# A decoder layer with windowed attention and routed experts: whole-array matmuls, smaller weight pieces, two loads from another queue, and a new order on VectorE and ScalarE

## The chip, the cores and the metric

The kernel runs on all 8 cores of one Trainium2 chip, one batch element per core, with no traffic between the cores. The metric is the time of one execution in microseconds on the device, of the slowest core. Shown are the median of three runs and one profiled execution.

## What is computed

For each of 8 sequences of 2048 rows and 1024 columns, the reference computes, cut to what matters:

```python
q, k, v = x @ Wq + bq, x @ Wk + bk, x @ Wv + bv      # 16 query heads, 4 key/value heads, 64 wide
q, k = rope(q), rope(k)
mask = (abs(i - j) <= 256) | is_global[i] | is_global[j]   # 4 global positions
a = softmax(q @ k.T / 8 + where(mask, 0, -inf)) @ v
x = layernorm(x + a @ Wo + bo)
w, sel = top_k(x @ gate_w.T, 2); w = softmax(w)      # 8 experts, each 1024 x 1024
x = layernorm(x + sum(w[e] * (x @ expert_w[e].T) for e in sel))
```

## The kernel before

The program is written out engine by engine (`sync_program` L473, `gpsimd_program` L554, `tensor_program` L674, `scalar_program` L1059, `vector_program` L1218); every wait is a semaphore written by hand, so the order of the work is the order of the code. On each core it goes through four stages.

**Setup (to about 74 us).** x and the attention weights are loaded, keys, values and the queries of the first chunk of 512 rows are made, and the rows of the four global positions are prepared.

**Attention (74 to 326 us).** A loop of `NSTEP` = 32 steps. Step i takes a pair of row tiles k = i // 4 and a group of heads j = i % 4. A step has up to five units u of key tiles (`units_of`). Unit 1 pairs the two outermost key tiles, both of which need an edge mask; units 2 and 3 have one masked block each, units 0 and 4 none. For a unit, TensorE makes the scores in one of two PSUM tiles (`scores`, L770), ScalarE takes the exponential into `ES` (`score_exp`, L1073), GpSimd multiplies the masked blocks (L618), and TensorE makes P·V and the sums of the rows (`pv`, L792 and L797). `pv_globals` (L809) adds the keys at the global positions. ScalarE then inverts the sums by a logarithm and an exponential (`denominators`, L1087 and L1089), and VectorE multiplies P·V by the inverse (`divide`, L1439). P·V of step i+1 waits for the division of step i, since it uses the same PSUM.

Between these, each step holds a piece of other work that goes through two further PSUM banks `wb` in turns (`work_turns`): half an output projection of a row tile (`project`), the gate (`gate`) in even steps or the transposes (`row_tile_transposes`) in odd steps, scores of the global keys (`global_keys`) in some, and the queries of a later chunk (`queries`). Apart from the first chunk's queries, all of these were split by `by_columns` (L734): each 128 × 128 weight tile is loaded as two halves of 64 columns, and two matmuls run side by side. VectorE adds the residual to a projection (L1445), takes the statistics of the row tile (`x1_variance`, L1450 and L1452), copies the gate's results and chooses (`gate_choice`, L1497), copies the transposed columns (`columns_copy`, L1485), and does the division of the previous step behind those two copies. In even steps from 4 to 26, and in a few later ones, GpSimd adds the bias of the output projection to a row tile of x behind the mask of unit 1 (`add_bo`, L600).

In steps 2, 5, 8, 11, 14 and 21 GpSimd's queue also gets a DMA that reads one expert's fp32 weights (4 MB) from HBM and writes them back to HBM as bf16 (`expert_convert`, L564), in pieces of at most `PIECE` bytes of the source. In steps 17 and 27 experts 0 and 1 are loaded straight into SBUF in the same way (L559). SyncE's queue carries the rows of x in (L498) and the finished rows `x1s` out (L520).

**Routing (326 to 361 us).** The last two row tiles are projected and normalised, then VectorE works out the rank of each token in its expert and the tables for the gathers. The converted experts 2 to 7 are loaded by SyncE's queue into the places of buffers that the attention no longer needs:

```python
for ex in range(2, 5):
    converted_load(ex)

e.wait_ge(s_x1p, 4)
e.wait_ge(s_ix, 1)
for i in range(4):
    e.wait_ge(s_rg[i], 16)
for ex in range(5, 8):
    converted_load(ex)
```

**Experts (361 to 549 us).** 39 tiles of 128 gathered rows. GpSimd gathers (L642), TensorE transposes (L1026) and multiplies (L1052), ScalarE copies the result into one of two buffers `YB` (`results`, L1183), and SyncE's queue stores it (L536). From tile 2 on, ScalarE waits for the store of the tile two before. Then the rows are gathered back, added and normalised.

## Time and profile before

| | |
|---|---|
| median of 3 runs | 549.09 us (547.55 to 550.08) |
| profiled execution | 550.93 us, span of its slowest core (core 4) 549.1 us |
| spans of the eight cores | 531.5 to 549.1 us |
| TensorE busy on core 4 | 453.1 us, 5493 matmuls and as many weight loads |
| VectorE, ScalarE, GpSimd busy | 325.3, 264.6, 264.3 us |
| DMA | 27347 packets, 91.83 MB |
| instruction packets (queue 8) | 46, 0.75 MB |

In the rows, PE is TensorE's matmuls, PEld its weight loads, DVE VectorE, ACT ScalarE, POOL GpSimd and SP SyncE; a q behind a name is the engine's queue of DMA issues. A row of a timeline gives the start in microseconds from the start of the span, the duration, the engine, the line of the kernel, and the tiles written and read; the bracket gives the idle time before it and what ended it ("issue": nothing that the profile shows). The shape behind a tile name is the part of the array used: `128*64` is a half, `128*128` the whole. In a view of DMA queues the last number of a queue is its share of the time of 16 engines, and a row of issues gives the KB of each and the median time from issue to landing.

### The profile page before, as it was taken

The numbers are of one execution on the slowest core, as the hardware profiler recorded it, in microseconds if no ns is written. First come the engines' busy times: TensorE is split into PE (matmuls) and PEld (weight loads), VectorE is DVE, ScalarE is ACT, GpSimd is POOL, SyncE is SP. The second block draws the span as 40 slices with busy tenths as digits, with TensorE's granted clock in tenths as the row PEclk, the third lists the DMA queues.
The fourth block names the chain that finished last, engine by engine and source line by source line (L and its number), as shares of the span: only waits on it lengthen the run. The fifth ranks groups of instructions, "written<-read, shape, count | busy, mean of one in ns | idle before, by whom it ended". The sixth has DMA issues, their size and how long they took to land.

```text
span 549.1 us, 13566 instructions; the slowest of 8 cores (531.5 to 549.1 us)
## 1 busy us (share of the span) xinstructions
PE 453.1 (83%) x5493; PEld 250.6 (46%) x5493; DVE 325.3 (59%) x680; ACT 264.6 (48%) x382; POOL 264.3 (48%) x226
## 2 busy tenths in 40 slices
PE   0999977998979999998997875367599999999950
PEld 0755743554435555554554443333255555555520
DVE  8387855565646877775564658711011467676786
ACT  0143166775747777776776622000122255455562
POOL 8201026576738677677778450042023455554221
PEclk9999899898989999999998998569599999999995
DMA  8999827797959597539414529169445588888774
GB/s 143 177 190 192 161 80 93 85 121 133 107 105 126 128 133 148 142 78 178 151 61 95 138 93 382 63 197 365 166 134 173 174 250 286 268 263 267 240 248 154
DMA packets 27347, 91.83 MB, mean 167 GB/s; under 512 B 3408, under 2 KB 4052, under 8 KB 26392
## 3 DMA queue, kind: packets, MB, share of 16 engines
q0 software_dynamic: 12304, 44.87, 44.1%
q1 hardware_dynamic: 12824, 39.02, 20.2%
q10 hardware_dynamic: 2160, 7.08, 4.1%
q8 instruction: 46, 0.75, 0.6%
q14 instruction: 13, 0.11, 0.1%
HBM read 94.38 MB, written 35.39 MB: 236 GB/s over the span
## 4 chain that ended last, share of the span: by engine, by line
PE 65%; DVE 13%; DMA 10%; issue 5%; POOL 3%; ACT 3%; POOLq 0%; DVEq 0%; ACTq 0%
PE mp L1052 23%; PE wb L734 15%; PE pv L792 6%; PE sp L770 5%; DMA ys<-YB 5%; DMA XB<-xfm 3%; DVE RL L1450 3%; PE mp_t L1026 3%; PE pv L797 3%; PE wb L741 2%; POOL ES L618 2%; PE wb L697 1%; DVE AT L1439 1%; ACT ES L1073 1%; PE pv L809 1%
## 5 line engine op out<-in xcount | busy, mean ns | idle before, releaser
L618 POOL TENSOR_TENSOR ES<-ES,CB 128x512 bf16<-128x512 bf16 (+1 forms) x88 | 124.6, 1434 | 128.5 <-ACT ES L1073 128.5
L1073 ACT ACTIVATE ES<-sp 128x1024 bf16<-128x1024 f32 (+1 forms) x152 | 145.7, 999 | 59.7 <-PE sp L770 59.7
L1052 PE MATMUL mp<-EW,XGT 128*128 x608 | 141.4, 387 | 10.8 <-ACT YB L1183 10.8
L1183 ACT CAST YB<-mp 128x1024 bf16<-128x1024 f32 x38 | 38.4, 1012 | 125.7 <-PE mp L1052 109.0
L1052 PEld LDWEIGHTS mp<-EW,XGT 128*128 128x128 bf16 x608 | 58.9, 99 | 76.9 <-issue 16.1
L642 POOL DMA_INDIRECT XG<-x1s,RI x39 | 37.1, 951 | 94.7 <-PE mp_t L1026 65.4
L1687 DVE COPY XGT<-mp_t 128x1024 bf16<-128x1024 bf16 x39 | 27.0, 692 | 92.8 <-PE mp_t L1026 92.7
L792 PE MATMUL pv<-ES,VB 128*32 128x256 bf16 (+1 forms) x1408 | 52.7, 259 | 11.3 <-DVE AT L1439 6.8
L770 PE MATMUL sp<-QP,KB 64*128 64x512 bf16 (+1 forms) x352 | 55.3, 350 | 5.9 <-issue 3.4
L734 PE MATMUL wb<-WO,AT 128*64 128x512 bf16 x448 | 55.8, 392 | 0.8 <-issue 0.7
L1445 DVE TENSOR_TENSOR XP<-wb,XR 128x512 f32<-128x512 f32 x28 | 19.3, 691 | 61.9 <-PE wb L734 61.9
L734 PE MATMUL wb<-XB,WQ 128*64 128x512 bf16 x384 | 48.8, 399 | 1.1
L797 PE MATMUL pv<-ES,CB 128*32 128x256 bf16 (+1 forms) x704 | 44.7, 258 | 3.4 <-issue 3.4
L600 POOL TENSOR_TENSOR XR<-XR,BOB 128x512 f32<-128x512 f32 x32 | 45.3, 1437 | 1.5 <-DMA XR<-xstd 1.5
L792 PEld LDWEIGHTS pv<-ES,VB 128*32 128x32 bf16 x1408 | 32.3, 97 | 23.4 <-DVE AT L1439 13.4
L734 PEld LDWEIGHTS wb<-WO,AT 128*64 128x64 bf16 x448 | 23.4, 112 | 28.1 <-issue 11.8
L659 POOL DMA_INDIRECT AT<-ys,RI x14 | 17.6, 1258 | 35.4 <-DMA ys<-YB 28.6
L770 PEld LDWEIGHTS sp<-QP,KB 64*128 64x128 bf16 x352 | 17.1, 93 | 37.2 <-issue 31.9
L734 PEld LDWEIGHTS wb<-XB,WQ 128*64 128x64 bf16 x384 | 21.5, 115 | 21.2 <-issue 3.3
L1026 PE MATMUL mp_t<-CB,XG 128*128 128x128 bf16 x312 | 24.4, 224 | 7.3 <-DMA XG<-x1s,RI 7.3
L1026 PEld LDWEIGHTS mp_t<-CB,XG 128*128 128x128 bf16 x312 | 21.3, 100 | 16.1 <-DMA XG<-x1s,RI 7.4
L1439 DVE TENSOR_TENSOR AT<-pv,LR 128x512 bf16<-128x512 f32 x32 | 21.7, 677 | 9.0 <-ACT LR L1089 9.0
(210 smaller groups left out, 603.9 us busy)
## 6 DMA issues: line engine op xcount, KB each, us to landing
ewb<-ewt POOLq DMA_DIRECT2D x6, 2048.0 KB, 22.7
EW<-ewb SPq DMA_DIRECT2D x6, 2048.0 KB, 16.3
ys<-YB SPq DMA_DIRECT2D x38, 256.0 KB, 3.6
XR<-xstd SPq DMA_DIRECT2D x16, 512.0 KB, 5.9
out<-ZA ACTq DMA_DIRECT2D x12, 512.0 KB, 3.7
XB<-xfm POOLq DMA_DIRECT2D x8, 512.0 KB, 22.7
EW<-ewt POOLq DMA_DIRECT2D x2, 2048.0 KB, 17.4
x1s<-AT SPq DMA_DIRECT2D x14, 256.0 KB, 4.4
```

The lines of the kernel that those rows point to most:

```text
L600: e.tensor_tensor(XR[r][:, cols], XR[r][:, cols], BOB[:, cols], ALU.add).then_inc(s_xb, 1)
L618: e.tensor_tensor(v, v, bc(CB[:, mask:mask + 1], mdims), ALU.mult).then_inc(s_mask, 1)
L642: e.indirect_dma_start(XG[a % 4][:], None, x1_d[:, :], IndirectOffsetOnAxis(ap=RI[:, R_ID + a:R_ID + a + 1], axis=0)).then_inc(s_rg[a % 4] ...
L734: m = e.matmul(out[h], weights[:, h], moving, start=start, stop=stop)
L770: m = e.matmul(bc(sp[b][:, o:o + 1], [[256, 2], [1, 128 * nq]]), KB[64 * s:64 * (s + 1), kt:kt + 128], bc(QP[c][64 * s:64 * (s + 1), q:q + ...
L792: e.matmul(pv_b[0][32 * h:32 * (h + 1), q:q + 128 * nq], VB[:, v:v + 32], ES[:, w:w + 128 * nq], start=(u == 0 and half == 0), stop=False)
L797: e.matmul(pv_b[1][32 * h:32 * (h + 1), q:q + 128 * nq], CB[:, B_ONES:B_ONES + 32], ES[:, w:w + 128 * nq], start=(u == 0), stop=False)
L1026: i = e.transpose(mp_t[a % 2][:, 128 * ci:128 * (ci + 1)], XG[a % 4][:, 128 * ci:128 * (ci + 1)], ident)
L1052: i = e.matmul(mp[a % 2][:, 512 * half:512 * (half + 1)], XGT[a % 2][:, 128 * ci:128 * (ci + 1)], EW[:, DynSlice(v + (1024 * ci + 512 * ha ...
L1073: e.activation(dst, src, AF.Exp, scale=0.125).then_inc(s_sr[n % 2], 1)
L1183: e.copy(YB[a % 2][:], mp[a % 2][:]).then_inc(s_yr, 1)
L1439: e.tensor_tensor(at_tiles(i), bc(pv_b[0][:, 0:1], [[256, 2], [128, 2], [1, 128]]), bc(LR[i % 2][:, 0:1], [[0, 2], [128, 2], [1, 128]]), A ...
```

## The change

1. `by_columns` is gone: queries, projections, global keys, gate and transposes use the whole array, with half as many instructions. 448 pairs of 512-column matmuls, 104 pairs of the gate and 112 pairs of transposes become one instruction each.
2. `PIECE` goes from 8192 to 2048 bytes for the six conversions and the two direct loads, and the late loads get a `max_dma_last_dim` of 4096 bytes (a row of 16 KB went in one piece before).
3. Load 5 waits only for the last sums of the projections. Loads 6 and 7 are issued from ScalarE, ahead of its expert results, with the waits that loads 5 to 7 had.
4. The division of step i moves from the start of VectorE's step i+1, behind gate choice and copy, into step i, behind the projection's residual and ahead of the statistics. ScalarE does the fifth exponential of the next step behind `denominators` instead of ahead of it.
5. Unit 1's mask is two multiplications of 4 × 128 columns instead of one over 1024.
6. In the first step `pv_globals` waits for the first half of the global rows (`s_vgo`), and for the rest only in step 2.

```diff
-PIECE = 8192
+PIECE = 2048
+LOAD_PIECE = 4096
...
-            e.dma_start(EW[:, EWS * ex:EWS * (ex + 1)], eb_d[ex - 2, :, :]).then_inc(s_ew[ex], 16)
+            e.dma_start(EW[:, EWS * ex:EWS * (ex + 1)], eb_d[ex - 2, :, :],
+                        max_dma_last_dim=LOAD_PIECE).then_inc(s_ew[ex], 16)
...
-
         e.wait_ge(s_x1p, 4)
-        e.wait_ge(s_ix, 1)
-        for i in range(4):
-            e.wait_ge(s_rg[i], 16)
-        for ex in range(5, 8):
-            converted_load(ex)
+        converted_load(5)
...
-                i = by_columns(wk_b[b][:, 0:8], XT[t % 2][:, 128 * ci:128 * (ci + 1)],
-                               GWS[:, 8 * ci:8 * (ci + 1)], ci == 0, ci == NC - 1)
+                i = e.matmul(wk_b[b][:, 0:8], XT[t % 2][:, 128 * ci:128 * (ci + 1)],
+                             GWS[:, 8 * ci:8 * (ci + 1)], start=(ci == 0), stop=(ci == NC - 1))
...
             if i == 0:
+                e.wait_ge(s_vgo, 2)
+            if i == 2:
                 b, turn = TURN["xpv",]
                 e.wait_ge(s_wr[b], turn + 1)
...
-                for u in range(1 if i > 0 else 2, UNITS[i + 1]):
+                for u in range(1 if i > 0 else 2, 4):
                     score_exp(i + 1, u)
             denominators(i)
+            if i + 1 < NSTEP and UNITS[i + 1] > 4:
+                score_exp(i + 1, 4)
...
+        e.wait_ge(s_x1p, 4)
+        e.wait_ge(s_ix, 1)
+        for i in range(4):
+            e.wait_ge(s_rg[i], 16)
+        for ex in range(6, 8):
+            e.wait_ge(s_eb[ex - 2], 16)
+            e.dma_start(EW[:, EWS * ex:EWS * (ex + 1)], eb_d[ex - 2, :, :],
+                        max_dma_last_dim=LOAD_PIECE).then_inc(s_ew[ex], 16)
...
-        k.then_inc(s_wr[b], 1)
+            k.then_inc(s_wr[b] if g == 3 else s_vgo, 1)
...
-            if i > 0:
-                divide(i - 1)
...
                 projected(*projection_at(i))
+            divide(i)
             if var is not None:
                 x1_variance(var)
```

How the order moves, first on VectorE in an even step of the attention, before (L1445 the residual of a projection, L1450 and L1452 the statistics, L1497 to L1480 gate results and choice, L1439 the division):

```order
L1445 TENSOR_TENSOR XP_63<-wb,XR_68 128x512 [waits x_row_plus_bo,work_full0]
L1450 BN_STATS RL<-XP_64 128x6 [waits work_read1,work_read0]
L1450 BN_STATS RL<-XP_64 128x6
L1452 BN_AGGR RL<-RL 128x2 [waits vector_steps]
L1497 COPY RL<-wb 128x8 [waits work_full1]
L1478 MAX RL<-RL 128x8 [waits work_read1]
L1480 MAX_INDEX RU<-RL 128x8 [waits vector_steps]
L1439 TENSOR_TENSOR AT<-pv,LR_95 128x2x2x128 [waits denominator_inverse]
```

and the same place after (L1440, L1445 and L1447, L1492 to L1475, L1434):

```order
L1440 TENSOR_TENSOR XP_63<-wb,XR_68 128x512 [waits x_row_plus_bo,work_full0]
L1434 TENSOR_TENSOR AT<-pv,LR_95 128x2x2x128 [waits denominator_inverse]
L1445 BN_STATS RL<-XP_64 128x6 [waits work_read1,work_read0]
L1445 BN_STATS RL<-XP_64 128x6
L1447 BN_AGGR RL<-RL 128x2 [waits vector_steps]
L1492 COPY RL<-wb 128x8 [waits work_full1]
L1473 MAX RL<-RL 128x8 [waits work_read1]
L1475 MAX_INDEX RU<-RL 128x8 [waits vector_steps]
```

The division went ahead of three instructions of statistics and three of the choice. In odd steps it went ahead of the copy of the transposed columns.

Second, SyncE's queue between attention and experts, before (L502 the late loads, L536 the stores of expert results):

```order
L502 DMA EW<-ewb 128x8192 [waits pv_full,expert_converted0,score_full1,score_full0]
L502 DMA EW<-ewb 128x8192 [waits expert_converted1]
L502 DMA EW<-ewb 128x8192 [waits expert_converted2]
L502 DMA EW<-ewb 128x8192 [waits rows_gathered2,rows_gathered1,rows_gathered3,rows_gathered0,expert_converted3,index_psum_full,x1_tail_half_sums]
L502 DMA EW<-ewb 128x8192 [waits expert_converted4]
L502 DMA EW<-ewb 128x8192 [waits expert_converted5]
L536 DMA ys<-YB_86 128x1024 [waits expert_psum_read]
```

and after:

```order
L504 DMA EW<-ewb 128x4x2048 [waits pv_full,expert_converted0,score_full1,score_full0]
L504 DMA EW<-ewb 128x4x2048 [waits expert_converted1]
L504 DMA EW<-ewb 128x4x2048 [waits expert_converted2]
L504 DMA EW<-ewb 128x4x2048 [waits expert_converted3,x1_tail_half_sums]
L534 DMA ys<-YB_86 128x1024 [waits expert_psum_read]
```

Two loads left this queue, and the fourth lost its wait for the gathers. They stand on ScalarE now, between the gate's exponential (L1162) and the first copy of an expert result (L1178):

```order
L1162 ACTIVATE RF<-RF 128x16 [waits gate_difference]
L1170 DMA EW<-ewb 128x4x2048 [waits rows_gathered2,rows_gathered1,rows_gathered3,rows_gathered0,expert_converted4,index_psum_full,x1_tail_half_sums]
L1170 DMA EW<-ewb 128x4x2048 [waits expert_converted5]
L1178 CAST YB_86<-mp 128x1024 [waits expert_psum_full]
L1178 CAST YB_87<-mp 128x1024 [waits expert_psum_full]
L1178 CAST YB_86<-mp 128x1024 [waits expert_rows_stored0,expert_psum_full]
```

The copies of tiles 0 and 1 are behind the two issues, and from tile 2 on they wait for stores as before.

Third, GpSimd in an even step with bias rows, before (L618 the masks, L600 the bias):

```order
L618 TENSOR_TENSOR ES<-ES,CB 128x1024 [waits score_read1]
L600 TENSOR_TENSOR XR_69<-XR_69,BOB 128x512 [waits x_row_landed1]
L600 TENSOR_TENSOR XR_69<-XR_69,BOB 128x512
L618 TENSOR_TENSOR ES<-ES,CB 128x4x128 [waits score_read0]
L618 TENSOR_TENSOR ES<-ES,CB 128x4x128 [waits score_read1]
```

and after, with a conversion ahead of it (L562, L610, L598):

```order
L562 DMA ewb<-ewt 2048x512
L610 TENSOR_TENSOR ES<-ES,CB 128x4x128 [waits score_read1] x2
L598 TENSOR_TENSOR XR_69<-XR_69,BOB 128x512 [waits x_row_landed1]
L598 TENSOR_TENSOR XR_69<-XR_69,BOB 128x512
L610 TENSOR_TENSOR ES<-ES,CB 128x4x128 [waits score_read0]
L610 TENSOR_TENSOR ES<-ES,CB 128x4x128 [waits score_read1]
```

One mask became two, ahead of the bias and the other two masks; the conversion was one of 512 × 2048 elements before.

## Rows read from the trace of the kernel before

**Rows 1.** All cores: span and mean granted TensorE clock.
```profile
core 0: 531.5 us, clock 0.942
...
core 4: 549.1 us, clock 0.933
```

**Rows 2.** Windows of core 4: stretch, its us, each engine's busy us (instructions), granted clock, DMA share, GB/s.
```profile
74.00:326.00 252.00, 225.06 (x3889) 121.73 (x3878) 158.34 (x317) 171.57 (x244) 171.53 (x126) 0.97 0.63 112
...
391.00:529.00 138.00, 137.79 (x822) 70.10 (x823) 74.99 (x109) 58.18 (x83) 58.94 (x58) 0.98 0.69 220
```

**Rows 3.** Timeline of PE, core 4: start, us, what, idle before; first and last stall.
```profile
94.74 0.29 PE L797 MATMUL pv<-ES,CB 128*32 128x256 bf16 x3 [3.38 <-issue]
...
97.02 3.23 PE L734 MATMUL wb<-XB,WQ 128*64 128x512 bf16 x16
...
256.98 0.29 PE L792 MATMUL pv<-ES,VB 128*32 128x256 bf16 x2 [1.89 <-issue]
```

**Rows 4.** DMA queues, core 4, 91.3 to 94.8 us: packets, MB, share of 16 engines.
```profile
q0 software_dynamic: 88, 0.36, 92.9%
q8 instruction: 1, 0.02, 3.7%
```

**Rows 5.** DMA, core 4, 107 to 129 us (last: KB each, us to landing).
```profile
q0 software_dynamic: 520, 2.08, 82.3%
...
XR<-xstd SPq DMA_DIRECT2D x2, 512.0 KB, 9.5
```

**Rows 6.** DMA, core 4, 231 to 242 us.
```profile
q1 hardware_dynamic: 288, 0.79, 20.0%
...
XR<-xstd SPq DMA_DIRECT2D x1, 512.0 KB, 3.5
```

**Rows 7.** Timeline of SyncE's queue, core 4, the late loads.
```profile
364.35 1.27 SPq L502 DMA_DIRECT2D EW<-ewb  x3
```

**Rows 8.** Timeline of ScalarE, core 4, expert results.
```profile
389.96 1.93 ACT L1183 CAST YB<-mp 128x1024 bf16<-128x1024 f32 x2 [16.70 <-DMA ys<-YB]
```

**Rows 9.** Timeline of PE, core 4, experts 3 and 4.
```profile
376.39 3.62 PE L1052 MATMUL mp<-EW,XGT 128*128 x16
...
391.21 6.31 PE L1052 MATMUL mp<-EW,XGT 128*128 x16 [10.76 <-ACT YB L1183]
```

**Rows 10.** Timeline of PE, core 4, halves of the array (128*64).
```profile
226.46 0.42 PE L734 MATMUL wb<-GWS,XT 128*64 128x8 bf16 x16
227.00 1.92 PE L734 MATMUL wb<-XB,WQ 128*64 128x512 bf16 x16
```

**Rows 11.** Timeline of PE, core 4, whole array (128*128).
```profile
331.09 0.34 PE L982 MATMUL mp_g<-GWS,XT 128*128 128x8 bf16 x8
331.30 1.89 PE L958 MATMUL mp<-WO,AT 128*128 128x512 bf16 x8
```

**Rows 12.** Waits of core 4, 284 to 326 us: who waited for whom, us, times, longest.
```profile
PE pv L792 <- DVE AT L1439: 6.3, 5, 2.7
```

**Rows 13.** Timeline of GpSimd and PE, core 4, a step with bias rows.
```profile
230.38 2.13 POOL L618 TENSOR_TENSOR ES<-ES,CB 128x1024 bf16<-128x1024 bf16 x1 [3.25 <-ACT ES L1073]
...
235.43 2.27 POOL L618 TENSOR_TENSOR ES<-ES,CB 128x512 bf16<-128x512 bf16 x2
...
237.80 0.39 PE L792 MATMUL pv<-ES,VB 128*32 128x256 bf16 x8
```

**Rows 14.** Waits of core 4, 100 to 275 us.
```profile
PEld wb L734 <- DVE XT L1485: 1.3, 4, 0.3
```

**Rows 15.** Timeline of PE, core 4, first step.
```profile
77.78 0.38 PE L809 MATMUL pv<-EGM,VGZ 64*128 64x256 bf16 x3 [1.50 <-DVE VGZ L1432]
```

**Rows 16.** Timeline of GpSimd, core 4, the first conversion.
```profile
83.36 0.69 POOL L564 DMA_DIRECT2D ewb<-ewt  x1
```

**Rows 17.** Groups by form of core 4: busy us, mean ns.
```profile
L618 POOL TENSOR_TENSOR ES<-ES,CB 128x512 bf16<-128x512 bf16 x64 | 74.1, 1174 | 74.4 <-ACT ES L1073 74.4
...
L618 POOL TENSOR_TENSOR ES<-ES,CB 128x1024 bf16<-128x1024 bf16 x24 | 51.0, 2126 | 54.1 <-ACT ES L1073 54.1
```

More of the change, by code:

```diff
@@ L105, in masks_before @@
 def masks_before(i, u):
-    return sum(bool(masked_blocks(a // 4, b)) for a in range(i + 1) for b in range(UNITS[a]) if (a, b) < (i, u))
+    return sum(len(masked_blocks(a // 4, b)) for a in range(i + 1) for b in range(UNITS[a]) if (a, b) < (i, u))
 def bank_uses(i, b):
@@ L376, in build_program @@
     s_vgz = sem("global_rows_ready")
+    s_vgo = sem("own_global_sums_ready")
     s_egm = sem("global_key_exp_masked")
@@ L729, in late_values @@
                 values(qc, h)
-        def by_columns(out, weights, moving, start, stop):
-            for s in range(2):
-                h = slice(64 * s, 64 * (s + 1))
-                m = e.matmul(out[h], weights[:, h], moving, start=start, stop=stop)
-            return m
         def queries(c, p):
@@ L739, in queries @@
             for ci in range(NC):
-                if c == 0:
-                    i = e.matmul(wk_b[b][:, 0:512], pair_weights(p, ci),
-                                 chunk_columns(c, ci), start=(ci == 0), stop=(ci == NC - 1))
-                else:
-                    i = by_columns(wk_b[b][:, 0:512], pair_weights(p, ci), chunk_columns(c, ci),
-                                   ci == 0, ci == NC - 1)
+                i = e.matmul(wk_b[b][:, 0:512], pair_weights(p, ci), chunk_columns(c, ci),
+                             start=(ci == 0), stop=(ci == NC - 1))
             i.then_inc(s_wf[b], 1)
@@ L781, in pv @@
             if masked_blocks(k, u):
-                e.wait_ge(s_mask, masks_before(i, u) + 1)
+                e.wait_ge(s_mask, masks_before(i, u) + len(masked_blocks(k, u)))
             else:
@@ L816, in global_keys @@
                 query_ready(c, p)
-                i = by_columns(wk_b[b][:, 0:512], KGZ[:, 128 * p:128 * (p + 1)], QP[c][:, 512 * p:512 * (p + 1)],
-                               p == 4 * k, p == 4 * k + 3)
+                i = e.matmul(wk_b[b][:, 0:512], KGZ[:, 128 * p:128 * (p + 1)], QP[c][:, 512 * p:512 * (p + 1)],
+                             start=(p == 4 * k), stop=(p == 4 * k + 3))
             i.then_inc(s_wf[b], 1)
@@ L826, in project @@
             for ci in range(NC):
-                i = by_columns(wk_b[b][:, 0:512], AT[:, 1024 * t + 128 * ci:1024 * t + 128 * (ci + 1)],
-                               WO[:, 1024 * ci + 512 * half:1024 * ci + 512 * (half + 1)],
-                               ci == 0, ci == NC - 1)
+                i = e.matmul(wk_b[b][:, 0:512], AT[:, 1024 * t + 128 * ci:1024 * t + 128 * (ci + 1)],
+                             WO[:, 1024 * ci + 512 * half:1024 * ci + 512 * (half + 1)],
+                             start=(ci == 0), stop=(ci == NC - 1))
             i.then_inc(s_wf[b], 1)
@@ L835, in row_tile_transposes @@
             for ci in range(NC):
-                for s in range(2):
-                    j = 1024 * t + 128 * ci + 64 * s
-                    i = e.transpose(wt_b[b][64 * s:64 * (s + 1), 128 * ci:128 * (ci + 1)], AT[:, j:j + 64], ident)
+                j = 1024 * t + 128 * ci
+                i = e.transpose(wt_b[b][:, 128 * ci:128 * (ci + 1)], AT[:, j:j + 128], ident)
             i.then_inc(s_wf[b], 1)
```

17 lines of the change are left out of this document (5 added, 12 removed).

## The prediction, made before the changed kernel was run

> **What bounds the kernel now.** I read the table of cores first. They run one program and differ by 17.6 us [rows 1], so the slowest carries stalls that the fastest lacks. The windows split core 4's span: in the attention stage (74 to 326 us) TensorE is busy 225.06 of 252 us, in the expert stage (391 to 529) 137.79 of 138 [rows 2]. TensorE bounds both; what can be gained is where it idles and, with little to give, its own work. The routing chain between the stages is VectorE's, and the change leaves it alone.
>
> The timeline of TensorE shows the idle time. First, six stalls that no engine released ("issue"), between 91 and 257 us: 3.38, 2.35, 0.71, 3.38, 1.04 and 1.89 us, 12.75 in all; the first and the last stand in [rows 3]. In the first, the only traffic beside the weight conversion is one instruction packet [rows 4]: TensorE had run out of program, and the packet stood behind conversion packets. All six lie inside conversions. Core 0 has only 1.74 us of this kind, which is most of why it is faster. A stall costs twice, since the granted clock then falls from 2.4 to 1.2 GHz: eight query matmul pairs took 3.23 us [rows 3] where they take 1.92 [rows 10].
>
> Second, the start of expert tile 4: TensorE idles 10.76 us and its next 16 matmuls take 6.31 us at the low clock, against 3.62 [rows 9]. The row names ScalarE, but ScalarE itself sat 16.70 us waiting for the store of tile 0's result [rows 8]. That store was put on SyncE's queue at 369.4, behind three 2 MB loads issued at 364.35 [rows 7]. Third, waits for the division before P·V, 6.3 us after 284 us [rows 12].
>
> **The change, part by part**, against the profiled execution's own 550.93 us (span 549.1).
>
> 1. *Late loads.* Load 5 no longer waits for the routing and goes at 334 us, under that chain; 6 and 7 go on ScalarE's queue, so stores on SyncE's queue have no load ahead of them. ScalarE has nothing else to do until tile 0 is ready at 368.3, so its new waits hold up nobody. A store then shares the engines with 4 KB packets in turn; it has from 369.4 to the end of tile 2 at about 376. Gain 10.76 + (6.31 − 3.62) = **−13.4**. What is late next is tile 6's load, 4 MB from 364.4, at the 362 GB/s or so of that stretch about 12 us, needed 22 us later.
>
> 2. *Conversions in 2 KB pieces.* A packet now takes 82.3% of 16 × 22 us over 520, 557 ns [rows 5]. While conversions run, a 512 KB row load lands after 9.5 us, without them after 3.5 [rows 5, 6]: other queues take turns with these packets. What a quarter packet costs the trace doesn't show: at least 122 ns as the packets of [rows 6] (20.0% of 16 × 11 us over 288), at most 557. I take 557/4 = 139, since the packets are bound by bytes, so a turn is a quarter as long. Fetches came up to 3.4 us too late after waiting several turns; at a quarter nearly all come in time. I keep 1.5 us: **−11.2**, bounds 0 and −12.75. Three of the stalls led to a low clock, about 1.5 us each (3.23 − 1.92, and 3.52 − 1.92 for a projection at 157.9): **−4.5**, bounds 0 and −4.8. The conversion itself keeps some 18 us and is not waited for. GpSimd's issue is 0.69 us for 512 pieces [rows 16]; fourfold it would be 2.1 us more, six times, under its idle time before the next mask. I take 0, bound +4.
>
> The Trainium skill, "DMA: Bandwidth & Descriptors", section "Queues, rings and completion order", says that an engine changes queue only after a whole packet of descriptors, typically 9 to 17. By it and the row's 557 ns a turn is 5 to 9 us now and an estimated 1.3 to 2.4 after, the same cure; but if the software queue packs more small descriptors into a turn, term 2 is nothing (rival A).
>
> 3. *Division ahead of statistics*, and ScalarE's logarithm ahead of the fifth exponential. The division no longer stands behind statistics, gate choice and copy (about 2.5 us). Of 6.3 us [rows 12] I take **−4.5**: the masks and the projection's PSUM bank are late next, by up to 1 us each. The low clock after the 1.49 us wait at 293 goes too: **−1.0**. Before 284 us the queries cover this wait.
>
> 4. *Whole array.* Halves run in pairs, so a group of eight 512-column products takes 1.92 us in halves [rows 10] and 1.89 whole [rows 11]: 56 such groups or part groups × 0.03 = 1.6. The gate gains more, as it is bound by its many short instructions: start to next start 0.54 us in halves [rows 10], 0.21 whole [rows 11], 13 × 0.33 = 4.3, of which the late steps hide some. Fourteen transposes lie between 0 and 0.33 each, nearer 0. Together **−4.8**, bounds −2 and −9.
>
> 5. *First step.* P·V with global keys waits for 6 of 12 products instead of all: **−1.5** [rows 15].
>
> 6. *Short masks.* 24 masks of 2126 ns become two of 1174 [rows 17]: 24 × 0.22 us on GpSimd. In steps with bias rows it has no slack: the second mask ends at 235.43 + 2.27 = 237.70, its P·V starts at 237.80 [rows 13]. Six of the twelve early ones are tight (the other six have a global-key group ahead of them, 0.9 us): 6 × 0.22, and they give back some of term 4: **+2.0**, bounds 0 and +5.
>
> 7. *The new wait.* The division now stands ahead of the transposed columns' copy. In the four steps with global keys the queries already wait for that copy, 1.3 us in all [rows 14]; the division adds 0.68 us ahead of it, of which the copy's own wait for the transposes takes back some 0.2: 4 × 0.45 = **+1.8**, bounds 0 and +2.7.
>
> Sum: −13.4 − 11.2 − 4.5 − 5.5 − 4.8 − 1.5 + 2.0 + 1.8 = −37.1, so 513.8 us. The median of the runs is 1.8 us below the profiled time: **512.0 us**. Core 0 checks it: without its 1.74, some 14 of late loads and terms 3 to 7 (8) it is at 508 of span, and slow cores start the stage 2 us later.
>
> **Rivals.** *A: the pieces don't help.* The fetches wait for as many bytes as before, or for HBM. For: no row shows small packets in this queue. Against: row loads interleave with conversions. Terms of 2 fall away: 512.0 + 15.7 = **527.7**.
>
> *B: the stores still wait*, since all queues share the 16 engines, which are full at 365 to 389 us. Stores landing only with the 4 MB, about 17 us after 364.4 at the pace of the 6 MB (25.5 us to 389.9), hold tile 4 for 2 us and perhaps the clock: **515**. The skill's "Trainium Kernel Development and Optimization", Key Constraints, says that issuing from several engines saves issue time only; by it this is the case.
>
> *C: small packets are dear, and it is slower.* Six conversions and two loads pass GpSimd's one queue, 128 packets each per engine, from 83.4 us [rows 16]. The eighth, expert 1, is wanted at about 331: that holds up to 242 ns a packet. From 279 ns on it lands where tile 1 starts today (368.6) and the whole gain is gone; at 320 ns it lands at 411 and the kernel takes about **580**. For: an upper bound of 557. Against: packets of other queues at 122, half that threshold.
>
> *D: the change does less than it says*: GpSimd's tight steps and the new wait eat terms 3 and 4 wholly (+8): **520**.
>
> **How the numbers follow.** Forecast 0.62, A 0.16, B 0.06, C 0.04, D 0.12. Forecast, B and D lie within 504 (terms 6 and 7 nothing, all stalls gone) and 523. To leave out only 2 in 10 the range reaches over A: **503 to 530**. A measurement of this kernel tells about 0.5%, 2.7 us, from no change. Slower comes from C and a piece for unseen costs of GpSimd's issue: 0.05; same 0.02; faster **0.93**.
>
> **What would show it.** TensorE's idle before tile 4 under 1 us; row loads during conversions landing within 5 us; no "issue" wait above 0.5 us; all cores within 8 us; P·V waiting for the division under 1 us after 284; new waits for the copy in four steps. It is wrong if issue stalls stay (A), or if weight loads 0 and 1 land after 331 us (C).

## The result, and the profile after

The changed kernel takes **526.93 us** (median of four executions, 522.08 to 531.56), against 548.32 us (546.82 to 550.08) for the kernel before on the same chip. The ratio is 0.9579, with a 95% interval from 0.9503 to 0.9656. Faster was right, and the range held. The number I gave, 512.0, was 15 us too low; the time is all but that of rival A (527.7), partly by chance, as the last part shows. Executions in which the cores of one die took over 1% longer at a lower clock, or which took over 1.5% more than the fastest of their kernel, are left out of all ratios and of all times below; so run 6 is read on cores 4 to 7 of its profile, and run 9 has two executions. A ratio is estimated from several executions of both kernels, and is not exactly the quotient of the two medians given.

The profiled execution took 522.08 us (before: 550.93). Its table of cores:

```profile
core 1: 520.3 us, clock 0.953
core 2: 508.9 us, clock 0.957
...
core 7: 519.3 us, clock 0.956
```

The cores still differ, by 11.4 us against 17.6 [rows 1]. Core 2 has no stall of over 0.5 us for instructions and is at 508.9. My cross-check had put core 0 at 508; it is at 512.1, with 0.6 us of stalls. The slowest, core 1, shows what is missing. Its timeline of TensorE, from the one long stall on (start, duration, what, in brackets the idle time before and its releaser):

```profile
117.21 0.37 PE L779 MATMUL pv<-ES,CB 128*32 128x256 bf16 x1 [5.04 <-issue]
...
120.18 3.13 PE L811 MATMUL wb<-WO,AT 128*128 128x512 bf16 x8
```

Its windows around that (stretch, its length, busy us with instructions of PE, PEld, DVE, ACT and POOL, granted clock, DMA share, GB/s), and the DMA queues during the stall, from 112.1 to 117.1 us (packets, MB, share of 16 engines):

```profile
112.00:117.00 5.00, 0.17 (x7) 0.00 (x0) 1.51 (x3) 0.84 (x1) 3.37 (x3) 0.89 1.04 143
117.00:120.00 3.00, 2.79 (x32) 1.43 (x31) 0.00 (x0) 0.56 (x1) 0.00 (x0) 0.50 1.08 159
120.00:123.00 3.00, 3.00 (x10) 0.99 (x8) 0.00 (x0) 2.07 (x4) 1.15 (x1) 0.55 1.01 110
```
```profile
q0 software_dynamic: 429, 0.44, 86.2%
q1 hardware_dynamic: 71, 0.27, 16.6%
q8 instruction: 1, 0.02, 1.1%
```

This is the picture of [rows 3, 4] again, and larger: TensorE is out of program for 5.04 us (longest before on core 4: 3.38) while the instruction queue moves one packet and the weight conversion fills the engines. Then the clock is at its lower level (0.50 is 1.2 GHz), and eight long products take 3.13 us in place of 1.90. The small pieces did not cure it.

The packet also tells when the stall ends. In narrower windows of the same view it starts at about 114.7 us and has landed at 115.7; TensorE goes on at 117.21, 1.55 us later. This is so in every case: the fourteen profiled executions (the two kernels and the twelve runs below) hold 279 "issue" waits of over 0.5 us on TensorE between 60 and 330 us, and each of them ends 0.9 to 1.6 us after an instruction packet of that core has landed, a packet that mostly takes about 1 us to move. So these waits are for instructions. When a packet was asked for is not in the trace: on core 4 before, the first stall begins at 91.36 us, its packet starts at 91.5 and takes 2.1 us. That the packets are late because of the conversions rests on runs 7 and 11 below.

Two stretches of the same core show what they are like, 83 to 105 us and 105 to 127 us (the last line: KB each, us to landing):

```profile
q0 software_dynamic: 2322, 2.36, 104.1%
```
```profile
q0 software_dynamic: 1803, 1.83, 81.4%
q1 hardware_dynamic: 144, 0.52, 8.1%
...
XR<-xstd SPq DMA_DIRECT2D x1, 512.0 KB, 13.9
```

A packet takes 104.1% of 16 × 22 us over 2322, 158 ns, near the 139 I assumed. With a share over 100%, the times of packets overlap, so 158 ns is not the time of one packet by itself. But a row load during this conversion lands after 13.9 us, where before it was 9.5 on core 4 [rows 5]. Over all row loads, the medians of the eight cores are 5.7 to 7.3 us, before 5.5 to 6.3. The packets became shorter, the wait did not.

The late loads are as foreseen. First SyncE's queue and the instructions on the experts' weights (duration least, median, most; first and last start), then ScalarE and TensorE around tile 4:

```profile
311.30 8.68 SPq L504 DMA_DIRECT2D EW<-ewb  x4
```
```profile
L1035 PE MATMUL mp<-EW,XGT x608: 379/379/634, 348.8 to 497.6; 128*128 x152
...
L1170 ACTq DMA_DIRECT2D EW<-ewb x2: 379/448/517, 350.1 to 350.6; - x2
```
```profile
363.87 1.01 ACT L1178 CAST YB<-mp 128x1024 bf16<-128x1024 f32 x1 [5.20 <-DMA ys<-YB]
...
371.02 1.01 ACT L1178 CAST YB<-mp 128x1024 bf16<-128x1024 f32 x1 [3.44 <-DMA ys<-YB]
```
```profile
374.79 2.32 PE L1035 MATMUL mp<-EW,XGT 128*128 x10
376.95 0.61 PE L1009 MATMUL mp_t<-CB,XG 128*128 128x128 bf16 x8
377.40 3.62 PE L1035 MATMUL mp<-EW,XGT 128*128 x16
```

Four loads leave SyncE's queue by 320 us, two go from ScalarE's at 350, and ScalarE waits 5.20 us for a store at most, where it waited 16.70 [rows 8]. TensorE has no idle time and no 6.31 us group there any more [rows 9]; the longest wait before tile 4 on any core is 1.02 us.

The waits of core 1 from 250 to 306 us hold no row for the division [rows 12]; GpSimd's masks are what is late now (waiting engine and line, for whom, us in total, times, longest):

```profile
PE pv L774 <- POOL ES L610: 3.0, 5, 0.8
...
PE sp L752 <- ACT ES L1056: 2.1, 5, 0.6
```

The wait for the columns' copy, 100 to 275 us [rows 14], and the gate on the whole array in a late step [rows 10, 11]:

```profile
PE wb L726 <- DVE XT L1480: 0.5, 3, 0.2
```
```profile
293.40 0.36 PE L831 MATMUL wb<-GWS,XT 128*128 128x8 bf16 x8
293.93 1.90 PE L811 MATMUL wb<-WO,AT 128*128 128x512 bf16 x8 [0.17 <-DVE XP L1440]
```

**A measure for all runs.** For each core I took two stretches from the rows by tile: *attention*, from the first P·V product (L774) to the last product of the last projection (L941), and *experts*, from the first to the last product with the experts' weights (L1035 and L1027); and from TensorE's timeline the sum of its "issue" waits of over 0.5 us within attention. Attention against stalls is close to a straight line over the eight cores of a kernel: 241.2 us + 1.35 us for each us of stall before, 235.7 + 1.28 after. The first number is attention without stalls; the slope says that a stall costs itself and about 0.3 us of low clock. In the other kernels the slope lies between 0.8 and 1.9, and the standard error of the first number between 0.4 and 2.3 us (0.1 in run 11), so one or two us in the column "without stalls" cannot be told apart. Means over the eight cores of each profiled execution:

| kernel | stalls | attention | without stalls | experts | wait for division | for masks |
|---|---|---|---|---|---|---|
| before | 7.7 | 251.6 | 241.2 | 165.9 | 6.8 | 1.0 |
| the change | 3.3 | 239.8 | 235.7 | 152.4 | 0.4 | 4.2 |
| pieces of 8 KB | 1.4 | 238.7 | 236.0 | 152.7 | 0.4 | 4.5 |
| loads back | 4.3 | 240.8 | 235.9 | 166.4 | 0.4 | 3.7 |
| halves back | 9.6 | 249.8 | 237.1 | 152.6 | 0.3 | 3.7 |
| long halves | 6.9 | 245.7 | 237.6 | 153.0 | 0.4 | 3.3 |
| order back | 4.9 | 247.4 | 242.3 | 152.8 | 6.8 | 2.1 |
| whole arrays alone | 1.8 | 246.1 | | 165.6 | 6.8 | 3.4 |
| pieces alone | 11.1 | 256.4 | | 164.6 | 6.8 | 1.2 |
| a quarter converted | 0.1 | 235.3 | 235.3 | 159.0 | 0.4 | 4.0 |
| 8 KB, one mask | 2.0 | 238.9 | 237.0 | 152.9 | 0.4 | 4.8 |
| 16 KB, one mask | 2.6 | 239.0 | 235.6 | 152.9 | 0.4 | 3.8 |

The two places are empty since the standard error is over 2 us there. The last two columns hold waits of any length.

Each row is one execution, and stalls change from one execution of a kernel to the next. The mean span of the eight cores, averaged over all executions counted, is a check on them:

| kernel | executions | mean span, us |
|---|---|---|
| before, in the three sets below | 9 each | 536.6, 538.1, 537.3 |
| the change | 3 | 517.4 |
| pieces of 8 KB | 6 | 516.4 |
| loads back | 9 | 532.4 |
| halves back | 5 | 525.7 |
| long halves | 4 | 523.5 |
| order back | 5 | 524.1 |
| late loads alone | 3 | 525.2 |
| whole arrays alone | 2 | 536.0 |
| pieces alone | 4 | 542.1 |

The profiled execution of the kernel before had 540.9 us, above the 535.1 to 540.2 us of its 27 executions in these sets, so its 7.7 us of stalls are probably more than usual.

### The profile page after: what moved, and what is told of

Its sections match the earlier page's. It is cut to its first block, busy times and chain, and to the rows that moved or that the text cites. A ratio compares the mean times of both kernels' runs of the same rounds, so it can differ in the third digit from the quotient of the medians.

```text
span 520.3 us, 12264 instructions; the slowest of 8 cores (508.9 to 520.3 us)
## 1 busy us (share of the span) xinstructions
PE 443.5 (85%) x4829; PEld 238.3 (46%) x4829; DVE 328.0 (63%) x680; ACT 262.9 (51%) x382; POOL 269.7 (52%) x250
## 3 DMA queue, kind: packets, MB, share of 16 engines
q1 hardware_dynamic: 14072, 34.83, 20.3%
## 4 chain that ended last, share of the span: by engine, by line
PE 67%; DVE 11%; POOL 7%; DMA 6%; ACT 4%; issue 3%; POOLq 0%
PE mp L1035 26%; PE wb L811 9%; PE wb L726 8%; PE sp L752 5%; PE pv L774 5%; POOL ES L610 4%; PE mp_t L1009 4%; DMA XB<-xfm 3%; POOL XR L598 3%; PE pv L779 2%; ACT ES L1056 2%; DVE XP L1440 2%; DVE RL L1445 1%; PE wb L689 1%; PE wb L702 1%
## 5 line engine op out<-in xcount | busy, mean ns | idle before, releaser
L610 POOL TENSOR_TENSOR ES<-ES,CB 128x512 bf16<-128x512 bf16 x112 | 128.0, 1167 | 112.2 <-ACT ES L1056 112.1
L1035 PE MATMUL mp<-EW,XGT 128*128 x608 | 138.7, 381 | 0.0
L1178 ACT CAST YB<-mp 128x1024 bf16<-128x1024 f32 x38 | 38.5, 1012 | 111.9 <-PE mp L1035 74.2
L1035 PEld LDWEIGHTS mp<-EW,XGT 128*128 128x128 bf16 x608 | 58.3, 98 | 63.9 <-issue 1.8
L634 POOL DMA_INDIRECT XG<-x1s,RI x39 | 37.1, 950 | 83.5 <-PE mp_t L1009 53.2
L726 PE MATMUL wb<-XB,WQ 128*128 128x512 bf16 x256 | 59.9, 380 | 3.5 <-DVE XP L1440 1.6
L774 PE MATMUL pv<-ES,VB 128*32 128x256 bf16 (+1 forms) x1408 | 53.5, 259 | 5.4 <-POOL ES L610 4.0
L1440 DVE TENSOR_TENSOR XP<-wb,XR 128x512 f32<-128x512 f32 x28 | 19.3, 691 | 57.2 <-PE wb L811 57.2
L811 PE MATMUL wb<-WO,AT 128*128 128x512 bf16 x224 | 54.4, 387 | 0.2 <-DVE XP L1440 0.2
L598 POOL TENSOR_TENSOR XR<-XR,BOB 128x512 f32<-128x512 f32 x32 | 44.3, 1404 | 0.0
L774 PEld LDWEIGHTS pv<-ES,VB 128*32 128x32 bf16 x1408 | 31.3, 97 | 23.5 <-issue 15.9
L726 PEld LDWEIGHTS wb<-XB,WQ 128*128 128x128 bf16 x256 | 23.0, 98 | 33.1 <-issue 3.5
L651 POOL DMA_INDIRECT AT<-ys,RI x14 | 17.3, 1238 | 34.7 <-DMA ys<-YB 31.9
L811 PEld LDWEIGHTS wb<-WO,AT 128*128 128x128 bf16 x224 | 19.9, 99 | 29.4 <-issue 10.0
L1434 DVE TENSOR_TENSOR AT<-pv,LR 128x512 bf16<-128x512 f32 x32 | 21.8, 682 | 4.2 <-ACT LR L1072 4.2
## 6 DMA issues: line engine op xcount, KB each, us to landing
XR<-xstd SPq DMA_DIRECT2D x16, 512.0 KB, 6.2
EW<-ewb SPq DMA_DIRECT2D x4, 2048.0 KB, 20.8
out<-ZA ACTq DMA_DIRECT2D x12, 512.0 KB, 4.2
XB<-xfm POOLq DMA_DIRECT2D x8, 512.0 KB, 23.9
```

Source lines behind the costliest of these rows:

```text
L598: e.tensor_tensor(XR[r][:, cols], XR[r][:, cols], BOB[:, cols], ALU.add).then_inc(s_xb, 1)
L610: e.tensor_tensor(v, v, bc(CB[:, mask:mask + 1], [[0, 4], [1, 128]]), ALU.mult).then_inc(s_mask, 1)
L634: e.indirect_dma_start(XG[a % 4][:], None, x1_d[:, :], IndirectOffsetOnAxis(ap=RI[:, R_ID + a:R_ID + a + 1], axis=0)).then_inc(s_rg[a % 4] ...
L726: i = e.matmul(wk_b[b][:, 0:512], pair_weights(p, ci), chunk_columns(c, ci), start=(ci == 0), stop=(ci == NC - 1))
L774: e.matmul(pv_b[0][32 * h:32 * (h + 1), q:q + 128 * nq], VB[:, v:v + 32], ES[:, w:w + 128 * nq], start=(u == 0 and half == 0), stop=False)
L811: i = e.matmul(wk_b[b][:, 0:512], AT[:, 1024 * t + 128 * ci:1024 * t + 128 * (ci + 1)], WO[:, 1024 * ci + 512 * half:1024 * ci + 512 * (ha ...
```

## The experiments

Four kernels took one part out of the change, run beside each other (the kernel before gave 545.5 us there).

**1. Conversions in 8 KB pieces again.**

```diff
-PIECE = 2048
+PIECE = 8192
```

> The changed kernel with the pieces of the conversions and direct loads back at 8192 bytes; nothing else differs. Waits of TensorE for nothing that the profile shows ('issue', over 0.5 us, 60 to 326 us), summed over the eight cores, were 61.6 us before and 26.0 us after. Theory 1, smaller packets give the instruction packets a turn sooner: the sum comes back to 50 us or more, and the time rises by 5 to 10 us, to about 533. Theory 2, the pieces do nothing and the fewer stalls come from the fewer instructions of whole-array matmuls or from chance: the sum stays at 20 to 35 us and the time within 3 us of 527.

523.6 us, ratio 0.9617 [0.9562, 0.9672]: not to be told from the change. The stalls are no more, rather fewer (11.4 us over eight cores against 26.0), and row loads land after 5.1 to 6.2 us (medians of the cores), against 5.7 to 7.3 with 2 KB. The pieces are not what took stalls away.

**2. Loads 5 to 7 on SyncE's queue behind the routing again**, and all late loads in rows of 16 KB.

```diff
-            e.dma_start(EW[:, EWS * ex:EWS * (ex + 1)], eb_d[ex - 2, :, :],
-                        max_dma_last_dim=LOAD_PIECE).then_inc(s_ew[ex], 16)
+            e.dma_start(EW[:, EWS * ex:EWS * (ex + 1)], eb_d[ex - 2, :, :]).then_inc(s_ew[ex], 16)
...
         e.wait_ge(s_x1p, 4)
-        converted_load(5)
+        e.wait_ge(s_ix, 1)
...
+        for ex in range(5, 8):
+            converted_load(ex)
```

> The changed kernel with loads 5 to 7 back on SyncE's queue behind the routing, in rows of 16 KB. Theory 1, the store of tile 0 stands behind the loads in that queue: TensorE idles 9 to 13 us again before tile 4 and the time rises by 12 to 14 us, to about 540. Theory 2, the loads share all engines anyway: the wait before tile 4 stays under 3 us, time 527 to 530.

540.9 us, ratio 0.9954 [0.9899, 1.0008]. Core 4, SyncE's queue and tile 4:

```profile
352.93 1.27 SPq L504 DMA_DIRECT2D EW<-ewb  x3
```
```profile
379.93 1.89 PE L1038 MATMUL mp<-EW,XGT 128*128 x4 [11.25 <-ACT YB L1173]
```

The wait is back on all cores, 8.3 to 14.2 us, and the expert stretch is 14.0 us longer. This is the cause of [rows 7, 8, 9]. By the slowest core, the rest of the change without this part cannot be told from the kernel before (the interval holds 1); by the mean span it gives 4.2 us.

**3. Halves of the array again** (queries, both projections, gate, transposes).

```diff
-                i = e.matmul(wk_b[b][:, 0:512], pair_weights(p, ci), chunk_columns(c, ci),
-                             start=(ci == 0), stop=(ci == NC - 1))
+                    i = by_columns(wk_b[b][:, 0:512], pair_weights(p, ci), chunk_columns(c, ci),
+                                   ci == 0, ci == NC - 1)
```

> The changed kernel with queries, projections, global keys, gate and transposes in halves again. Theory 1 (the prediction's term 4): 3 to 6 us slower than 527, with the gate's start-to-start time back at 0.54 us, plus one or two us of instruction stalls for the five packets more. Theory 2, other waits (GpSimd's masks) take what TensorE gains: within 2 us of 527, and GpSimd's waits of TensorE, 3.1 us a core after, fall by what TensorE loses.

534.3 us, ratio 0.9793 [0.9734, 0.9853]. The stalls are back, 76.9 us over eight cores. Attention without stalls is only 1.4 us longer, which is within the error. Core 6 has the longest stall of the study; its timeline, and the DMA queues in the second half of that stall, 149 to 152.8 us:

```profile
152.80 0.37 PE L789 MATMUL pv<-ES,CB 128*32 128x256 bf16 x1 [6.91 <-issue]
...
154.49 3.63 PE L726 MATMUL wb<-WO,AT 128*64 128x512 bf16 x16
```
```profile
q1 hardware_dynamic: 100, 0.28, 19.1%
q0 software_dynamic: 46, 0.04, 7.3%
q8 instruction: 1, 0.02, 1.6%
```

7.3% of 16 engines is about one engine, so the conversion seems to end unevenly. The instruction packet starts at 150.6 us, just after a last group of conversion packets, and TensorE goes on at 152.80.

**4. The old order on VectorE and ScalarE** (division behind statistics, fifth exponential in its place).

```diff
+            if i > 0:
+                divide(i - 1)
             if second_projection_at(i - 1) is not None:
...
                 projected(*projection_at(i))
-            divide(i)
...
-                for u in range(1 if i > 0 else 2, 4):
+                for u in range(1 if i > 0 else 2, UNITS[i + 1]):
```

> The changed kernel with the division back behind gate choice and copy, and the fifth exponential back ahead of the inversion. Theory 1 (terms 3 and 7): TensorE's waits for the division return, 5 to 6 us on each core after step 24, GpSimd's waits shrink by 2, and the time rises by 3 to 5 us. Theory 2: the masks are late in the same places, and the order is worth under 2 us.

531.5 us, ratio 0.9755 [0.9701, 0.981]. Core 4's waits, 250 to 320 us:

```profile
PE pv L774 <- DVE AT L1432: 6.8, 6, 2.7
```

That is the wait of [rows 12], and attention without stalls is 6.6 us longer (5.5 if a stall is priced at 1.3 in both kernels).

The second set asked what in the whole arrays does it, and for each part's worth without the others (before: 548.6 us).

**5. Only the long products in halves.**

```diff
-                i = e.matmul(wk_b[b][:, 0:512], AT[:, 1024 * t + 128 * ci:1024 * t + 128 * (ci + 1)],
+                i = by_columns(wk_b[b][:, 0:512], AT[:, 1024 * t + 128 * ci:1024 * t + 128 * (ci + 1)],
```

> The change with only its long products (512 moving columns: queries, scores' projections, output projection) in two halves of 64 columns again; gate and transposes stay whole. With all products in halves the instruction-fetch stalls of TensorE came back (26.0 us over the eight cores in the change, 76.9 with all halves) and the time was about 8 us above the change. Theory instruction count: the long products hold most of the added TensorE instructions, so the stalls come back (60 us or more over eight cores) and the time is 531 to 534. Theory array time: the stalls were chance, only the cost of the arrays counts, half of which is the gate's; stalls stay near 26 and the time is 528 (+1 to +2).

531.9 us, ratio 0.975 [0.9685, 0.9815]; stalls 55.5 us. Between my two figures, 60 and 26, and near the first: the long products bring most of the stalls back. The trace has 45 instruction packets here, 46 with all halves and before, 41 in the change.

**6. The late loads alone**, on the kernel before.

```diff
-        for ex in range(5, 8):
-            converted_load(ex)
+        converted_load(5)
...
+        for ex in range(6, 8):
+            e.wait_ge(s_eb[ex - 2], 16)
+            e.dma_start(EW[:, EWS * ex:EWS * (ex + 1)], eb_d[ex - 2, :, :],
+                        max_dma_last_dim=LOAD_PIECE).then_inc(s_ew[ex], 16)
```

> The kernel before with one part of the change alone: loads of the converted experts 6 and 7 from ScalarE's queue and all converted loads in 4 KB pieces. Theory (late loads are worth the idle time before tile 4 and its low clock, independent of the rest): the wait of tile 4 for ScalarE's YB is gone on all cores, -13 to -15, so 534 to 536. Rival (the loads only gain while the conversions are in small pieces, or the idle time turns into another wait): the wait of tile 4 stays over 3 us, or the time is above 542. Stalls for instructions should stay as before, near 60 us over eight cores, by either.

533.6 us, ratio 0.9734 [0.9675, 0.9792]. On cores 4 to 7 the expert stretch is 151.8 to 153.0 us, as in the change. The stalls of these four cores, which I expected to stay, are 20.3 us against 40.6 in the profiled execution of before. The loads come behind all of them, so this is how far stalls differ between executions of the same attention code.

**7. An eighth of each conversion.**

```diff
-            e.dma_start(eb_d[ex - 2, :, :], ew_d[ex, :, :], max_dma_last_dim=PIECE).then_inc(s_eb[ex - 2], 16)
+            e.dma_start(eb_d[ex - 2, :, 0:1024], ew_d[ex, :, 0:1024], max_dma_last_dim=PIECE).then_inc(s_eb[ex - 2], 16)
```

> The change with each conversion cut to the first 1024 of its 8192 columns, and the loads of the converted experts repeating that eighth eight times, so the transfers into SBUF keep their size (the output of the converted experts is left different from the reference). It takes nearly all the traffic of the conversions away and leaves every instruction. Theory (fetch stalls of TensorE come from instruction packets behind the conversions' traffic): stalls of over 0.5 us before tile 4 fall from 26.0 to under 4 us over eight cores, and all cores come within 4 us at 505 to 510, time 508 to 513. Rival (stalls are from something else than the conversions, or cost nothing of the end): stalls stay over 15 us or the time stays at 522 or more.

530.2 us, ratio 0.9665 [0.9611, 0.9719]. No core but two has a stall, and those have 0.7 us each. The time is not what I expected, because the experiment has a cost of its own: loads that read the same eighth eight times landed late, tile 4 waited 5.1 to 6.9 us, and the first product of the expert stage came 6.0 us later after the attention than in the change, behind its gather.

**8. 8 KB pieces and unit 1's masks in one operation.**

```diff
-                for q0, mask in masked_blocks(i // 4, u):
...
+                dims, mdims = [[256, 4], [1, 128]], [[0, 4], [1, 128]]
+                if len(blocks) == 2:
+                    dims, mdims = [[256, 4], [128, 2], [1, 128]], [[0, 4], [128, 2], [1, 128]]
```

> The change with conversions in 8 KB pieces again and the two edge masks of unit 1 in one operation again, all else of the change kept. Theory: the pieces gave nothing (523.6 with 8 KB pieces, 526.9 with 2 KB), and the short masks cost the POOL waits of 3.1 to 3.8 us on each core of which before had 0.5 to 1.1; so POOL waits fall under 1.5 us per core and the time is 519 to 523. Rival: the POOL waits come from TensorE arriving earlier (whole arrays), not from the mask's length; they stay at 3 us per core and the time is 523 to 527.

520.6 us, ratio 0.9505 [0.9451, 0.956]. Core 1 from 74 to 306 us:

```profile
PE pv L780 <- POOL ES L616: 4.1, 8, 0.8
```

The waits for masks did not fall (4.8 us per core against 4.5 with two masks), so the rival on the waits holds, though the time lies where the theory put it, for a reason that the theory does not give. It is the fastest kernel I ran; its interval overlaps that of the change and of run 1.

The third set (before: 545.9 us).

**9. Whole arrays alone**, on the kernel before: the reverse of the edit of run 3.

```diff
-                i = by_columns(wk_b[b][:, 0:512], AT[:, 1024 * t + 128 * ci:1024 * t + 128 * (ci + 1)],
+                i = e.matmul(wk_b[b][:, 0:512], AT[:, 1024 * t + 128 * ci:1024 * t + 128 * (ci + 1)],
```

> The kernel before with one part of the change alone: queries, projections, gate and transposes on the whole array (1,328 TensorE instructions and five instruction packets fewer). Theory (whole arrays also take away stalls for instructions): stalls of over 0.5 us before tile 4 fall from 61.6 us over the eight cores to under 35, and the time is 8 to 12 us lower, 537 to 541; the wait of tile 4 and the division's wait stay as before. Rival (they save only the array's own time, my -4.8): stalls stay over 50 and the time is 543 to 545. Rival (the time saved is waited away at the steps that the late loads and the division set): -0 to -2.

Two executions, 543.8 and 549.2 us, which give no interval. The stalls fell from 61.6 to 14.4 us over eight cores, more than I expected, and the time did not follow; it is nearest to the last rival. Core 4, 74 to 326 us:

```profile
PE pv L782 <- DVE AT L1428: 6.8, 6, 2.7
...
PE pv L782 <- POOL ES L618: 5.8, 6, 2.2
```

Waits for masks grow to 3.4 us per core, although the masks are the old ones, and the division's stay. In the profiled pair attention is 5.5 us shorter, but the profiled execution of before is a long one, as said above. By the mean spans whole arrays alone give 1.3 us, from two executions. What they give alone stays open, between nothing and some 5 us.

**10. Small pieces alone**, on the kernel before.

```diff
-PIECE = 8192
+PIECE = 2048
```

> The kernel before with one part of the change alone: conversions in 2 KB pieces in place of 8 KB. By my prediction it should take the stalls for instructions away and give -11 to -16 us (533 to 538). Theory now (the software queue moves several small packets in a turn, so the other queues wait as long as before): stalls stay at 45 to 80 us over eight cores, rows of XR still land after 7 to 13 us during a conversion, and the time is 547 to 551. Rival (small pieces cost queue time): 552 or more.

554.2 us, ratio 1.0141 [1.007, 1.0212]: slower, above my 547 to 551 and as the rival had it. The timeline of the slowest core, core 2:

```profile
151.08 0.61 PE L770 MATMUL sp<-QP,KB 64*128 64x512 bf16 x2 [3.66 <-issue]
...
152.47 2.73 PE L734 MATMUL wb<-WO,AT 128*64 128x512 bf16 x16
```

Stalls are 89.1 us over eight cores against 61.6, above the 80 that I had allowed. Attention is 4.8 us longer, and the rest of the program is not; the mean span is 4.8 us longer too. A conversion lands after 20.8 to 26.6 us (median of a core), before after 18.5 to 22.7, a row of x after 5.8 to 6.5 against 5.5 to 6.3.

**11. A quarter of each conversion**, with the loads in 4 KB pieces.

```diff
+        return bass.AP(v.tensor, v.offset, [v.ap[0], [0, 4], [1, 2048]])
...
+            e.dma_start(eb_d[ex - 2, :, 0:2048], ew_d[ex, :, 0:2048], max_dma_last_dim=PIECE).then_inc(s_eb[ex - 2], 16)
```

> The change with each conversion cut to the first 2048 of its 8192 columns, and the loads of the converted experts repeating that quarter four times, so the transfers into SBUF keep their size and their 4 KB pieces (the output of the converted experts is left different from the reference). With an eighth, all stalls for instructions were gone (0 on all cores), but its loads went in 2 KB pieces and the waits before tile 4 (5.4 to 8.8 us) and for the first gathers (11 to 14 us) hid what that is worth. Theory: with 4 KB loads the waits before tile 4 stay gone, stalls are under 6 us over eight cores, and all cores come within 5 us at 505 to 511, time 508 to 513. Rival (what the stalls cost is mostly given back elsewhere): stalls gone and the time still at 518 or more.

526.4 us, ratio 0.9663 [0.9572, 0.9754]. One stall of 0.6 us is left in eight cores, and attention takes 235.0 to 235.7 us on all of them, where it was 235.0 to 244.7 in the change. So the stalls come from the conversions' traffic, and they were all of the difference between cores in that stage. The total time again does not show it. The loads, on core 2 (the other cores 23.9 to 29.0 us):

```profile
EW<-ewb SPq DMA_DIRECT2D x4, 2048.0 KB, 29.9
```

In the change they land after 16.5 us on that core. By the time, my rival ("given back elsewhere") holds. What takes it back is this experiment's late loads: the expert stretch is 6.6 us longer than in the change, with 2.2 to 4.7 us of waiting before tile 4, and the stretch between attention and experts 3.1 us. That the repeated reading makes them late is likely, as nothing else about them changed, but was not tried by itself.

**12. 16 KB pieces, one mask.**

```diff
-PIECE = 2048
+PIECE = 16384
```

> The change with unit 1's masks in one operation again (as in the run with 521.7 us) and conversions in 16 KB pieces, larger than before and after. Theory (the size of the pieces hardly matters to the other queues, since small ones share a turn): 519 to 524, stalls 10 to 30 us over eight cores. Rival (a turn grows with the piece once it holds one piece alone, so instruction packets wait longer): stalls over 50 us and the time 526 or more.

523.3 us, ratio 0.9587 [0.9535, 0.964], stalls 21.1 us, row loads 5.5 to 7.1 us, as the theory had it. (The 521.7 us named above is run 8, with all of its executions.) Between 8 and 16 KB nothing can be told apart.

## Why the prediction was right and wrong

It gave the sign and the range, and both rest on terms 1 and 3, which held. The point value failed on term 2, and what was left of term 2 came from a part to which I had not put it down. On the slowest cores of the profiled pair, attention fell from 258.2 to 244.7 us and the expert stretch from 165.8 to 152.3: 27.0 of the 28.85 us. I had put 37.1.

That the time came out at rival A's 527.7 is partly chance. A leaves the stalls as they were; they fell by 4.4 us per core in the profiled pair, and terms 3 to 7 together gave less than I had put.

1. *Late loads, −13.4.* The expert stretch fell by 13.5 in the mean of the cores, and taken out of the change the part costs 14.0 there. Right in place and size. Rival B is out: one core waits 1.02 us before tile 4, where I had said under 1, and the others less. Its rule from the Trainium skill ("Trainium Kernel Development and Optimization", Key Constraints), that issuing from several engines saves issue time only, does not describe this case: 13.5 us came from stores that no longer stand behind loads in one queue.
2. *Small pieces, −11.2 and −4.5.* **The step that failed.** My chain was: a packet a quarter as long, so a turn a quarter as long, so fetches arrive in time. The first link measured 158 ns against my 139. The second is false: rows wait as long as before or longer, and the stalls do not fall with the pieces (runs 1 and 10). That is rival A, with its reason ("the fetches wait for as many bytes as before"). Alone, the pieces cost 1.4% (run 10), so the truth lies past A towards C: small packets cost a little in this queue, not 580 us. The price of a stall was about right: 17.25 us for 12.75 is 1.35 a us, and the lines gave 1.35 and 1.28.

   The Trainium skill, "DMA: Bandwidth & Descriptors", section "Queues, rings and completion order", says that an engine changes queue only after a whole packet of descriptors. With 158 ns packets and 13.9 us to a row's landing, the trace agrees if several small ones fill one turn, the case that I gave rival A; no run counted the descriptors of a turn.
3. *Division ahead of statistics, −4.5 and −1.0.* The wait fell from 6.8 to 0.4 us per core; without the part, attention is 5.5 to 6.6 us longer, and the mean span 6.7. Right in place, and the size about right.
4. *Whole array, −4.8.* Wrong in its parts. The gate did not gain: start to next start is 0.53 us whole, 0.54 in halves, since the next product now waits for VectorE to free its PSUM bank. I had taken 0.21 from a place where the next product did not wait [rows 11]. Attention without stalls gained 1.4, within the error. But fewer instructions mean fewer fetches: with halves back, the stalls are 6.3 us per core more, which at 1.3 is 8 us and most of the 10 us by which attention grows (8.3 us in the mean span). One execution of each would be weak evidence, but seven profiled executions with whole arrays and whole conversions have 11.4 to 39.2 us of stalls over eight cores, and four with the long products in halves 55.5 to 89.1; only run 6, with halves and 20.3 us on its four cores, lies between. My term 2 was the right stall with the wrong cure.
5. *First step, −1.5.* The wait of [rows 15] is gone; the exponential's waits of over 0.5 us grew from 1.2 to 1.9 us per core over the stage.
6. *Short masks, +2.0.* Waits for masks grew by 3.2 us per core, but no run shows a part of the masks' form in it: they are as long with one operation (run 8) and appear with the old masks once arrays are whole (run 9). GpSimd was the next limit, reached by a TensorE that comes earlier. Which part brings it there is not settled: halves back leave 3.7 us of these waits, the old order 2.1.
7. *New wait for the copy, +1.8.* It came in the four steps that I named on seven cores, and in three on core 1. The weight loads' wait of [rows 14] grew from 1.3 to 2.6 us, the matmuls themselves waited 0.6 us. Smaller than I had put.

Terms 3 to 7 sum to −8.0; attention without stalls gave −5.5. The main miss is the slowest core: I left it 1.5 us of stalls, and core 7 had 7.3, core 1 6.0. Of the signs I named, tile 4 (but for 0.02 us on one core), the division and the waits for the copy came out; landings within 5 us, no stall over 0.5 us, and cores within 8 us did not. The 504 of my inner range does not follow from what I named for it: 512.0 less the 3.8 us of terms 6 and 7 and 1.5 us of stalls is 506.7.

**What stays open.** Why fewer instructions save so many stalls is argued, not shown: each packet then covers more of TensorE's time, so a late one is noticed less often. Five packets of 46 are 11%, the stalls fell by half or more. Nor is it shown how the parts reinforce each other: against run 1 of the same set, taking out loads, whole arrays or order cost 17.3, 10.7 and 7.9 us, 36 in all (with 2 KB pieces), where run 1 is 21.9 below before. By the mean spans, taking whole arrays out costs 8.3 us, and alone on the kernel before they give 1.3. Masks and division, as next limits, explain a part. And the loads' new queue and their 4 KB pieces were not tried apart.

## What to carry to other kernels

When a wait ends with traffic of another queue, ask whether the packet's length or the bytes ahead of it set the wait; a run with small packets alone, which costs one line, tells it. An engine's instruction stream is traffic too: on cores where TensorE stalls for instructions beside bulk transfers, count its instructions, and try merged half-array products before tuning the transfer. Here the merging paid beside the other parts, and hardly alone, where TensorE then waited for other engines. Take the gain of a shorter group from a place with the same consumer behind it, since here the PSUM bank behind it decided whether 0.3 us existed.

## What was not expected of the hardware

- Every one of 279 stalls for instructions ended 0.9 to 1.6 us after an instruction packet had landed, with small and large conversion packets alike.
- A stall for instructions can last 5.04 and even 6.91 us, with one packet of 16 KB or so moved in it, and the granted clock then stays near 0.50 for about 6 us (117 to 123 us on core 1).
- In the software queue a packet a quarter as large took 158 ns in place of 557, yet more time per byte; with small pieces alone (run 10) a conversion landed 2.5 us later in the mean of the cores' medians, after 23.0 us.
- Loads of 2 MB that read one quarter of each row four times took 29.9 us to land on core 2, where loads of the whole rows took 16.5, with the same bytes and 4 KB pieces.
